# Attention: the folded score columns leave the mixing product, and GpSimd forms the scores from the mixed values

## What was changed

The 8 folded score columns are dropped from the projected values and from the mixing product, which has 129 columns now. The row of score weights is loaded once into the attention stage. For each head GpSimd multiplies the mixed values by it and adds up the 16 features of each row in halves (8, 4, 2, 1); VectorE multiplies these sums by the reciprocal where it multiplied the folded columns before. The composition moves from slot 1 to slot 3 of a step: its first part on VectorE from slot 1 to 3, ScalarE's exponential from slot 2 to 4, and the second part on VectorE (`composition_weights`) from slot 3 to 5.

```diff
-V_SCORE, V_ONE, V_QUERY = V_ALL, V_ALL + ROWS_V, V_ALL + ROWS_V + 2
+V_ONE, V_QUERY = V_ALL, V_ALL + 2
...
-            for n, source in enumerate([raw[:, k, 0:V_ALL] for k in range(KT)] + [v_bias[:, 0:V_ALL]]):
-                vec.tensor_tensor(prod_v[:, n].rearrange("p (r d) -> p r d", d=HEAD_DIM),
...
-            for n, out in enumerate([raw[:, k, V_SCORE:V_ONE] for k in range(KT)] + [v_bias[:, V_SCORE:V_ONE]]):
-                vec.tensor_reduce(out, prod_v[:, n].rearrange("p (r d) -> p r d", d=HEAD_DIM), X_AXIS,
-                                  ALU.add).then_inc(fold_step, step.one())
...
-    COMPOSE_SLOT = 1
+    COMPOSE_SLOT = 3
...
+                sp.dma_start(score_row[:], ws_in[0, QUERY_V:QUERY_V + HEAD_DIM].partition_broadcast(P)
+                             ).then_inc(score_row_in, 16)
...
+                pool.wait_ge(score_row_in, 16)
...
+                    pool.wait_ge(mixed_ready, head.at(GROUPS, GROUPS))
+                    pool.wait_ge(composed, head.at(1, 0))
+                    pool.tensor_tensor(product[:],
+                                       mixed[head.half][:, :, 0:V_ALL].rearrange("p t (r d) -> p t r d", d=HEAD_DIM),
+                                       score_row[:].unsqueeze(1).unsqueeze(1).to_broadcast([P, TILES, ROWS_V, HEAD_DIM]),
+                                       ALU.mult).then_inc(pool_step, sums.one())
+                    n = HEAD_DIM // 2
+                    while n > 1:
+                        sums.wait()
+                        pool.tensor_tensor(product[:, :, :, 0:n], product[:, :, :, 0:n], product[:, :, :, n:2 * n],
+                                           ALU.add).then_inc(pool_step, sums.one())
+                        n //= 2
+                    sums.wait()
+                    pool.tensor_tensor(dots[:], product[:, :, :, 0], product[:, :, :, 1],
+                                       ALU.add).then_inc(dots_ready, 1)
+                    pool.wait_ge(dots_ready, head.at(1, 1))
                     pool.wait_ge(weight_ready, head.at(1, 1))
-                    pool.wait_ge(composed, head.at(1, 0))
...
-                        vec.tensor_tensor(weight[:], m[:, :, V_SCORE:V_ONE], column(recip[:], TILES, ROWS_V),
+                        vec.wait_ge(dots_ready, head.at(1, 1))
+                        vec.tensor_tensor(weight[:], dots[:], column(recip[:], TILES, ROWS_V),
```

More of the change, by code:

```diff
@@ L1293, in stage_project @@
         ws = sb("ws", [P, QUERY_V + HEAD_DIM + 1])
-        prod_v = sb("prod_v", [P, KT + 1, V_ALL])
         fold_in, fold_step, power_ready, folded = (
@@ L1603, in _, with stage_attention @@
                 trips(vec, trip_of)
-def stage_attention(nc, parts_d, values_d, attended, tail):
+def stage_attention(nc, parts_d, values_d, attended, tail, ws_in):
     ALL = BATCH * HEADS
@@ L1641, in stage_attention @@
         product = sb("product", [P, TILES, ROWS_V, HEAD_DIM])
+        score_row, dots = sb("score_row", [P, HEAD_DIM]), sb("dots", [P, TILES, ROWS_V])
         max_ps = [room.ps(f"max{n}", [P, 512]) for n in range(HALVES)]
@@ L1645, in stage_attention @@
         turned_ps = max_ps[0][:].bitcast(BF16)[:, 0:P]
-        values_in = room.sem("values_in")
+        values_in, score_row_in, dots_ready = room.sem("values_in"), room.sem("score_row_in"), sem("dots_ready")
         constants, const_step = room.sem("constants"), room.sem("const_step")
@@ L2482, in network @@
             WfT=WfT, Wr1T=Wr1T, Wr2T=Wr2T, W_rT=W_rT, W_kT=W_kT, W_vT=W_vT, bf=bf, br2=br2, cols=tail_cols))
-        stage_attention(nc, parts, values, attended, tail)
+        stage_attention(nc, parts, values, attended, tail, Ws)
         clear_semaphores(nc)
```

## What the kernel has to compute

```python
score = softmax(einsum('bihd,bjhd->bhij', q, k))            # 16 heads of 16
v = lin(xn, Wv, bv).reshape(b, n, R, HD)                    # R = 8 rows of HD = 16
out = einsum('bhij,bjrd->bihrd', score, v)                  # the mixing product
qv = lin(xn, Wqv, bqv).reshape(b, n, H, 1, QK) / sqrt(QK)
comp = concatenate([broadcast(qv), out], -1) @ Ws.T + bs    # one score per head and row
comp = softmax(comp, axis=3)                                # over the 8 rows
out = (comp * out).sum(axis=3)
```

## Baseline

| what | before |
|---|---|
| median of 3 runs | 3635.78 us (3634.4 to 3636.08) |
| span of the profiled execution, first to last instruction | 3635.0 us |
| TensorE matmul busy | 3205.5 us, 88% |
| VectorE busy | 2314.9 us, 64% |
| ScalarE busy | 1318.0 us, 36% |
| GpSimd busy | 582.3 us, 16% |
| TensorE busy, granted clock, 2550 to 2700 us (inside the attention) | 149.91 of 150 us, 1.00 |
| mixing product, matmul records | 8192, busy 1054.7 us |

### Profiler output for the unedited kernel

One profiled execution on the slowest core, in us unless ns is written; L12 is line 12 of the kernel. 1 busy time (PEld: TensorE's weight loads), 2 busy tenths in 40 slices (PEclk: granted clock), 3 DMA queues, 4 the chain that ended last, 5 costly groups with the idle time before them and its releaser, 6 DMA issues. The chain is left out here.

```text
span 3635.0 us, 54594 instructions
## 1 busy us (share of the span) xinstructions
PE 3205.5 (88%) x18592; PEld 2606.8 (72%) x18592; DVE 2314.9 (64%) x4929; ACT 1318.0 (36%) x1827; POOL 582.3 (16%) x563
## 2 busy tenths in 40 slices
PE   4998957999999999955589999999999999995776
PEld 2777745777777777734458888888888888885665
DVE  4776556666556666558666666666666666636776
ACT  1444433232222222212334444444444444433443
POOL 0111120000000000014201221111111122223343
PEclk6999978999999999976689999999999999997888
DMA  3010021000000000023320000000000000001111
GB/s 111 18 35 18 24 96 48 18 7 18 13 18 7 13 18 6 12 69 107 124 79 18 17 17 17 17 18 19 19 18 17 17 17 17 18 1 61 49 49 38
DMA packets 103035, 118.60 MB, mean 33 GB/s; under 512 B 16948, under 2 KB 80116, under 8 KB 102396
## 3 DMA queue, kind: packets, MB, share of 16 engines
q1 hardware_dynamic: 102188, 116.57, 10.5%
q10 hardware_dynamic: 720, 0.40, 0.0%
HBM read 80.73 MB, written 31.98 MB: 31 GB/s over the span
## 5 line engine op out<-in xcount | busy, mean ns | idle before, releaser
L1830 PEld LDWEIGHTS at_out<-at_values,at_prob 128*128 128x128 f32 x8192 | 1035.6, 189 | 79.5 <-issue 2.3
L1830 PE MATMUL at_out<-at_values,at_prob 128*128 (+1 forms) x8192 | 1054.7, 280 | 0.0
L1897 DVE TENSOR_REDUCE at_half_max<-at_max 128x1 f32<-128x512 f32 x1024 | 658.6, 685 | 426.2 <-PE at_max L1795 420.2
L1872 ACT ACTIVATE at_prob<-at_score 128x1024 f32<-128x1024 f32 x512 | 524.3, 1024 | 746.3 <-PE at_score L1805 744.4
L1082 ACT ACTIVATE moe_hidden<-moe_hidden,moe_b 128x512 f32<-128x512 f32 x320 | 219.8, 689 | 718.5 <-PE moe_hidden L125 656.1
L1795 PE MATMUL at_max<-at_k_stack,at_q_stack 96*128 96x512 bf16 x1024 | 325.1, 387 | 24.0 <-DMA at_k_stack<-parts_dram 15.2
L1805 PE MATMUL at_score<-at_q_stack,at_k_stack 120*128 120x512 bf16 x1024 | 306.8, 380 | 0.4 <-ACT at_prob L1872 0.4
L1761 POOL TENSOR_TENSOR at_product<-at_mixed,at_weight 128x1024 f32<-128x1024 f32 x64 | 123.4, 1928 | 1141.8 <-DVE at_weight L1952 1141.8
L1204 DVE TENSOR_TENSOR moe_hidden<-moe_hidden,moe_spread 128x512 f32<-128x512 f32 x256 | 175.6, 686 | 202.8 <-ACT moe_hidden L1082 200.6
L123 PE MATMUL moe_hidden<-moe_x_t_hi,moe_w_hi 128*128 128x512 f32 x640 | 302.4, 472 | 0.0
L125 PE MATMUL moe_y<-moe_scaled_hi,moe_w_lo 128*128 128x512 f32 x640 | 254.9, 398 | 0.0
(11 more groups left out here) (365 smaller groups left out, 5059.9 us busy)
## 6 DMA issues: line engine op xcount, KB each, us to landing
parts_dram<-pj_parts SPq DMA_DIRECT2D x16, 768.0 KB, 3.5
at_q_stack<-parts_dram SPq DMA_DIRECT2D x384, 32.0 KB, 1.7
at_k_stack<-parts_dram SPq DMA_DIRECT2D x384, 32.0 KB, 1.7
moe_x<-x_ga_dram SPq DMA_DIRECT2D x16, 512.0 KB, 3.9
moe_load_staging<-in_moe_w_dram SPq DMA_DIRECT2D x16, 512.0 KB, 4.8
ga_x_ln<-in_x_dram SPq DMA_DIRECT2D x4, 1024.0 KB, 5.8
ga_x_res<-in_x_dram SPq DMA_DIRECT2D x4, 1024.0 KB, 5.7
x_ga_dram<-ga_x_res SPq DMA_DIRECT2D x8, 512.0 KB, 2.9
```

Of the source, the lines that this page charges most:

```text
L1830: mm = pe.matmul(bank[:, place:place + V_USED], prob[head.half][:, j, t * P:(t + 1) * P], values[:, b * TILES + j, 0:V_USED], start=(j == ...
L1872: act.activation(prob[scoring.half][:, t], score_ps[t % 2][:], ACT.Exp).then_inc(prob_ready, 1)
L1897: vec.tensor_reduce(half_max[:, t, half:half + 1], max_ps[half][:], X_AXIS, ALU.max).then_inc(max_read, 1)
```

## Timing with the edit

Run time went up by 6.0%.

The changed kernel takes 3854.35 us (3853.43 to 3855.41, 4 runs) against 3635.93 us: a ratio of 1.0598, 95% interval 1.0583 to 1.0613. That is 218 us more. By the two profiled executions 208 us of it lie in the 61 heads for which the composition runs beside the splitting of another head's maxima: from one transposition to the next they take 25.59 us on average instead of 22.19. The rest lies ahead of and behind them. The forecast was 3647 us.

A forecast was written before the change was run, and what follows sets the result against it. TensorE was taken to bound the attention. Terms: 12 us lost over 61 heads, 2.6 back from three others, 5 more at the end, 2 less in the fold: 12 us slower, 3647 us, between 3624 and 3660; chance of slower 0.66.

The forecast's parts named there:

- TensorE sets the pace: Attention stage: TensorE bounds the time, with the granted clock full and the engine busy in practically every slice.
- its transposition has no slack: TensorE's transposition of the split maxima: its weight load already waits for the last cast, so any later splitting delays it.
- TensorE would stand still about 0.91 us a head longer: Attention, slot 5: four weight operations ahead of the splitting on VectorE delay TensorE's transposition by their 0.91 us a head.
- the 12 that were forecast: Loss over the 61 heads: 0.91 us lost against 0.72 us gained, 0.19 us a head, 12 us in all.
- the columns' gain ahead of the two waits: Gain lost each head: 0.11 us at the mixing tile before the transposition, 0.05 us at the maxima pair awaiting VectorE.
- 6.9 ns and 56 us: Mixing product: eight columns fewer save about 6.9 ns on each of 8192 records, 56 us in all, before losses.
- The 2 us forecast for dropping the fold from the projection: Projection: without the fold a few small VectorE operations go, saving an estimated 2 us.
- The term for the end: End of the attention: nothing hides GpSimd's added score work for the last head, about 5 us more.
- The way to the other side: Splitting has slack or VectorE reaches slot 5 earlier; most of 56 us stays, about 3590 us; chance of faster 0.14.

## Looking back

### Why the prediction was wrong

The main cause of the loss: with the composition moved from slot 1 to slot 3, the last of the four VectorE operations that finish a head's weights ends just as VectorE begins to split another head's row maxima into three bf16 parts. That end starts GpSimd's product of the mixed values with these weights, and VectorE's small operations of the splitting, 0.17 us each, are held until GpSimd's instruction beside them is over. TensorE, which has to transpose the split maxima, stands still for 3.15 us in each of 61 heads. With GpSimd's product made to wait for the end of the splitting, and nothing else altered, the kernel took 3650.31 us instead of 3854.35: 204 of the 218 us. The same slot move made alone in the kernel before, with no score work on GpSimd and 137 columns, took 3951.2 us.

- **That TensorE sets the pace was right, and that its transposition has no slack nearly so.** TensorE was busy in practically all the time before; in the changed kernel it is busy in 87.87 of 100 us, and the wait ahead of the transposition is the new gap. The forecast read this from one step, and in that step a cast took 0.26 us instead of 0.17, to just behind the end of GpSimd's addition beside it. Over the attention of the kernel before, the transposition starts 0.24 us (median) after the last cast's end; where it waits for that cast, in the kernel after, it starts 0.06 us after it. So there were about 0.18 us of slack.
- **That TensorE would stand still about 0.91 us a head longer, the length of the four weight operations now ahead of the splitting, was the step that failed.** It stood still for 3.15 us. The forecast took the splitting itself at the length that it had before, and asked only what stands ahead of what on VectorE. It did not ask what the end of the four operations sets off. In the changed kernel the two subtractions of the splitting took 1.77 and 1.11 us instead of 0.17, each to the end of the GpSimd operation beside it, and so in all 61 heads. That is (1.77 + 1.11 - 2 x 0.17) = 2.54 us a head, over 61 heads 155 us. The Trainium skill, page "SBUF — State Buffer", section "Who interferes with whom", states that a VectorE instruction with two SBUF inputs contends with a GpSimd instruction that reads SBUF, and that whoever issues first holds the shared ports for the whole instruction. By that rule the subtractions should last until GpSimd's product ends; the trace agrees, 2716.45 us against 2716.42. The section counts casts among what can contend too, when their operands meet its conditions; when only the slot was moved, the casts were the ones held in 47 of 61 heads, the first for 1.92 us beside a product of 1.92 us.
- **The forecast had no term for the clock.** Behind every second standstill the granted clock falls to 0.50, the level of 1.2 GHz, and the next 16 mixing records take, in the step shown, 3.06 instead of 2.05 us. With 12 matmuls put into the standstill the clock stayed at 1.00 and the kernel took 3805.45 us, so the clock costs 49 us. The Trainium skill, page "TensorE: Matmul & The Clock Gate", section "What's actually happening", says that the clock has these two levels and follows how busy TensorE has been; the trace agrees with both.
- **The held subtractions and the clock make 155 + 49 = 204 us, just what the kernel with the waiting product gives back.** That this kernel, at 3650.31 us, came near the forecast of 3647 was luck. By its profiled execution, 13 us longer than that of the kernel before, the 61 heads cost 2.5 us and not the 12 that were forecast. The order alone costs a standstill of 0.60 us instead of some 1.07 (the 0.91, and the columns' gain ahead of the two waits): the four operations overlap their neighbours and put the splitting off by 0.70 us (it starts 2.03 us after the last read of maxima does, instead of 1.33), some of which the slack took up. The 8 columns save 5.1 ns a record, 42 us in all, not 6.9 ns and 56 us, so that a record got shorter by less than its columns; all mixing records together are busy for 1014.3 us there, against 1054.7. The 2 us forecast for dropping the fold from the projection do not show: its six VectorE operations took 1.4 us, and yet the first maxima tile of the attention starts at 1815.8 us instead of 1815.1. And the stage behind the attention, for which the forecast had no term, took 369.7 us instead of 364.3 with the same program; why stays open.
- **The term for the end was right.** GpSimd needs 5.12 us for the scores of the last head, and nothing hides them; about 5 us were forecast.
- **The way to the other side, most of the columns' gain kept because the transposition hardly slips, did not come about here.** The splitting had too little slack for the four operations. With them one slot later the kernel took 3629.47 us, 0.26% less than before; there the reads of the next maxima tiles come late, and TensorE loses 0.39 us a head at another place.

### What to carry to other kernels

When work is moved in an engine's program, look not only at what it now stands ahead of, but at what its end sets off, and lay the new start of that work beside the instructions of every other engine. An operation whose longest time in a trace is well over its median (a cast of 0.17 us that now and then takes up to 0.30) is worth a look at what ran beside it: a hold does not show as a wait. Where the pacing engine is made to stand still, ask also what its clock does afterwards, and price both.

### What the runs showed of the hardware that was not expected

- VectorE subtractions and casts of 8 elements a partition, 0.17 us long, took up to 1.80 and 1.92 us beside a GpSimd product of 1.92 us. Which of them is held turned on less than a tenth of a microsecond. With only the slot moved, both kinds occur in one execution: in the 14 heads whose first cast started 0.04 to 0.06 us ahead of the product, the casts took 0.17 us and the two subtractions were held; in the 47 heads whose first cast started 0.04 us behind it, all three casts were held and the subtractions took 0.17 us. In the kernel before, a reduction of 16 elements that started 0.02 us behind GpSimd's last addition (2602.63 against 2602.61 us) was not lengthened (0.17 us), while the cast after it was (0.26 us).
- In the changed kernel a standstill of 2.98 us on TensorE in each step of 24.8 to 26.4 us was followed by half clock in every second step. With only the slot moved, where the steps were about 27 us long, half clock followed every standstill, those of 2.92 us as well as those of 3.46. So the length of the gap alone did not decide it. A standstill of 0.44 us left the clock at 1.00 each time.
- The f32 mixing records take 0.1179 us with 137 columns and 0.1128 us with 129: 4.3% less time for 5.8% fewer columns.
